# Triangle layers: the output norm's root broadcast, multiply and residual add moved one step later, and to a place between the gate's projection and the centring

### What does this kernel compute?

```python
xn = _ln(_gn(x), norm_scale, norm_bias)                 # 256 x 256 positions, 32 channels
left  = (xn @ Wl + bl) * mask * sigmoid(xn @ Wlg + blg)  # 64 channels
right = (xn @ Wr + br) * mask * sigmoid(xn @ Wrg + brg)
out_gate = sigmoid(xn @ Wog + bog)
out = _banded_ingoing(left, right, 4)                   # 9 shifted products
out = _ln(out, out_norm_scale, out_norm_bias) * out_gate
x = x + out @ Wo + bo
```

### What was edited?

The planner puts each `bc3` pair in step `at + 1` and no longer `at`. On each of the three engines that the diff edits, the work moves from the end of a step to an earlier place: in the numbering and on TensorE behind the gate's projection and ahead of the centring, on VectorE ahead of the residual add of `y2`. ScalarE, GpSimd and the sync engine keep their code and follow the table. The last pair now has a step of its own (81).

```diff
                 for n in blk[::2]:
-                    steps[at]["bc3"] += [n, n + 1]
+                    steps[at + 1]["bc3"] += [n, n + 1]
                     at += 2 if at < 69 else 1
...
                     for k in st["lt"]:
                         fill(7, (l, "lt", k))
+                    for n in st["bc3"]:
+                        fill(bc3_bank(n), (l, "bc3", n))
                     for n in st["a3"]:
...
                         for n in st["a3"]:
                             project(l, "og", n, w_og, 4, flip=1)
+                        for n in st["bc3"]:
+                            rows, i = rstd_rows(l, "root3", n)
+                            cg = 64 * (i % 2)
+                            b = bc3_bank(n)
+                            wait_bank(b, (l, "bc3", n))
+                            nc.tensor.matmul(bank[b][:, :], sel3[cg:cg + 64, i // 2, :], rows[cg:cg + 64, :],
+                                             start=True, stop=True).then_inc(full[b], 1)
+                        for n in st["a3"]:
                             for p in range(2):
                                 wait_bank(p, (l, "c3", n, p))
...
                         for part in st["left"]:
                             left_side(l, part)
+                        for n in st["bc3"]:
+                            b = bc3_bank(n)
+                            v.wait_ge(full[b], use[l, "bc3", n])
+                            v.wait_ge(free[2], use[l, "y1", n])
+                            nc.vector.tensor_tensor(xn_unit(n), xn_unit(n), bank[b][:, :], ALU.mult).then_inc(free[b], 1)
                         for n in st["y2"]:
```

More of the change, by code:

```diff
@@ L786, in numbering @@
                         fill(band_bank(t), (l, "band", t))
-                    for n in st["bc3"]:
-                        fill(bc3_bank(n), (l, "bc3", n))
                     for b in st["root1"]:
@@ L1126, in _ @@
                             band(l, t)
[L1127 to L1133, removed]
             @block.scalar
@@ L1385, in _ @@
                             band(l, t)
[L1386 to L1390, removed]
                         for n in (STEPS[s - 1]["bc3"] if s else []) + (st["bc3"] if s == len(STEPS) - 1 else []):
```

### What does the profiler show before the change?

One profiled execution on the slowest core, in us unless ns is written; L12 is line 12 of the kernel. 1 busy time (PEld: TensorE's weight loads), 2 busy tenths in 40 slices (PEclk: granted clock), 3 DMA queues, 4 the chain that ended last, 5 costly groups with the idle time before them and its releaser, 6 DMA issues.

```text
span 2934.4 us, 37812 instructions
## 1 busy us (share of the span) xinstructions
PE 2367.4 (81%) x13018; PEld 745.2 (25%) x13018; DVE 2323.1 (79%) x2039; ACT 1853.2 (63%) x2534; POOL 2052.1 (70%) x1194
## 2 busy tenths in 40 slices
PE   4889888898888977578888788888878888887886
PEld 1243122442224321122222222222222222222221
DVE  5555565555656544369999999999999999999997
ACT  3534556345563434377877777787777778777773
POOL 2454234442445422259999999999999999999998
PEclk9999999999999988789999999999999999999997
DMA  4798315984149854767776776777677777777774
GB/s 162 227 329 256 108 45 188 332 279 124 59 148 322 288 165 124 164 151 174 181 187 165 186 175 176 181 181 185 169 186 176 179 176 181 186 171 183 178 176 113
DMA packets 257980, 538.30 MB, mean 183 GB/s; under 512 B 39624, under 2 KB 150992, under 8 KB 256896
## 3 DMA queue, kind: packets, MB, share of 16 engines
q1 hardware_dynamic: 230896, 469.09, 58.7%
q0 software_dynamic: 19040, 64.24, 7.7%
q10 hardware_dynamic: 7856, 2.56, 0.5%
HBM read 396.46 MB, written 139.33 MB: 183 GB/s over the span
## 4 chain that ended last, share of the span: by engine, by line
DVE 25%; issue 18%; PE 12%; ACT 11%; DMA 4%; SPq 2%; POOL 1%; ACTq 0%; DVEq 0%; POOLq 0%
DVE m_hs L473 12%; DVE m_pb L468 11%; ACT m_da L410 4%; PE m_pb L304 2%; DMA t_tile<-band_out 2%; ACT L366 1%; ACT m_act L358 1%; ACT L352 1%; PE t_bank L1016 1%; PE t_bank L1026 1%; PE m_py L284 1%; PE m_misc L242 1%; PE t_bank L1091 1%; SPq L908 1%; PE m_py L277 1%
## 5 line engine op out<-in xcount | busy, mean ns | idle before, releaser
L486 POOL TENSOR_TENSOR m_hs<-m_hs,m_cs 128x1024 f32<-128x1024 f32 x512 | 1200.2, 2358 | 129.0 <-DVE m_hs L473 129.0
L473 DVE TENSOR_TENSOR_SCAN m_hs<-m_da,m_pb 128x1024 f32<-128x1024 f32 x416 | 951.2, 2286 | 18.9 <-ACT m_da L410 4.5
L304 PE MATMUL m_pb<-m_dtx,late 64*128 64x512 f32 x1664 | 501.4, 676 | 234.3 <-DVE m_hs L473 226.8
L468 DVE TENSOR_TENSOR m_pb<-m_pb,m_bs 128x1024 f32<-128x1024 f32 x416 | 502.6, 1208 | 9.1 <-PE m_pb L304 8.8
L410 ACT ACTIVATE m_da<-m_dtb,m_a_neg 128x1020 f32<-128x1020 f32 x416 | 466.6, 1143 | 3.7 <-DVE m_hs L473 1.0
L1484 POOL TENSOR_TENSOR t_xc<-t_xc,big 128x512 f32<-128x512 f32 x96 | 120.3, 1270 | 335.5 <-DVE big L1390 335.3
L304 PEld LDWEIGHTS m_pb<-m_dtx,late 64*128 64x128 f32 x1664 | 155.4, 200 | 556.5 <-DVE m_hs L473 319.4
L284 PE MATMUL m_py<-m_hs,late 128*32 128x512 f32 x2048 | 277.0, 613 | 8.5 <-POOL m_hs L486 8.5
L1362 DVE SCALAR_TENSOR_TENSOR t_xc<-t_bank,t_vec,t_xc 128x512 f32<-128x512 f32 x96 | 72.0, 750 | 245.2 <-PE t_bank L1052 245.2
L1247 ACT ACTIVATE t_sq<-t_bank 128x512 f32<-128x512 f32 x192 | 106.6, 598 | 220.6 <-PE t_bank L1091 220.5
L1260 ACT ACTIVATE t_gate<-t_bank,t_small 128x512 f32<-128x512 f32 x192 | 121.4, 683 | 192.5 <-PE t_bank L1026 192.4
(11 more groups left out here) (160 smaller groups left out, 3849.9 us busy)
## 6 DMA issues: line engine op xcount, KB each, us to landing
m_dtb<-dt_rows SPq DMA_DIRECT2D x512, 512.0 KB, 5.7
late<-right_factor POOLq DMA_DIRECT2D x102, 512.0 KB, 5.9
right_factor<-t_tile SPq DMA_DIRECT2D x192, 256.0 KB, 3.6
t_tile<-band_out SPq DMA_DIRECT2D x183, 256.0 KB, 3.9
band_out<-t_vwin SPq DMA_DIRECT2D x48, 512.0 KB
band_out<-t_vwin SPq DMA_DIRECT2D x48, 480.0 KB
dt_rows<-m_dt SPq DMA_DIRECT2D x64, 256.0 KB, 4.6
t_xc<-in_x_cm SPq DMA_DIRECT2D x4, 2048.0 KB, 14.5
```

Of the source, the lines that this page charges most:

```text
L304: m = nc.tensor.matmul(pb[s % 2][:, half(n)], spread[rows, dg, :], dtx[par][rows, half(q)], start=True, stop=True)
L468: nc.vector.tensor_tensor(products, products, bs[q][:, :], ALU.mult).then_inc(u_done, 1)
L473: nc.vector.tensor_tensor_scan(hs[:, g % H_RING, :], decays, products, 0.0, ALU.mult, ALU.add).then_inc(h_ready, 1)
L486: nc.gpsimd.tensor_tensor(hs[:, g % H_RING, :], hs[:, g % H_RING, :], cs[q][:, :], ALU.mult).then_inc(hc_ready, 1)
```

### How fast was the old version?

| What | Value |
| --- | --- |
| time, median of three runs | 2934.1 us (2933.53 to 2937.6) |
| the profiled execution: time, span | 2936.21 us, 2934.4 us |
| mean granted TensorE clock | 0.938 |
| busy: TensorE, VectorE, GpSimd, ScalarE | 81%, 79%, 70%, 63% |
| L1390, VectorE multiply, x96 | 669 to 690 ns each, first at 263.2 us, last at 1223.6 us |
| chain that ended last: VectorE, issue, TensorE, ScalarE, DMA | 25%, 18%, 12%, 11%, 4% |

### Faster or slower?

Change in run time: -0.33%.

| | before | after |
| --- | --- | --- |
| time, median of 22 runs each | 2937.4 us | 2928.61 us |
| ratio to before, with its 95% interval | | 0.9967 (0.9956 to 0.9979) |
| the profiled execution: time, span | 2936.21, 2934.4 us | 2931.37, 2929.6 us |
| first, second, third triangle layer | 377.0, 382.1, 453.2 us | 387.9, 392.0, 424.9 us |
| the Mamba layer and the end | 1693.5 us | 1696.0 us |

The account below looks back on a forecast made before the run. The prediction took the third layer to be held by tile loads issued behind stores, with TensorE's centring waiting for tiles. Its terms, -16 - 13 + 3 = -26 us, gave 2908 us, between 2892 and 2925.

Parts of the forecast that it names:

- The queue's order as the reason: Third layer, sync queue: tile loads go out only behind a finished pair's stores; a step later they stand ahead of them.
- The size of that gain, 16 + 13 = 29 us: Third layer: 16 us back from its longer last part, another 13 us from TensorE's 41.7 us of waits for tiles.
- the forecast 16: Third layer, first to eighth pair's adds: 16 us back of the 32 us it takes beyond the second layer.
- the forecast 13: TensorE's 41.7 us of waits for tiles, which reach over the later steps too: another 13 us back.
- Half of the excess over the second layer: Third layer's last part, 121.0 us against 89.0 in the second: half of the 32 us more expected back, 16 us.
- The price in the first two layers, 3 us: New-root steps, first two layers: the broadcast's 2.20 us moves where TensorE is the limit; 0.5 us for each of six.
- The way to the other side: Loads slow by DRAM contention, nothing back, 2.20 us lost at nine roots: +20 us, 2954 us; slower by over 0.2%: 0.06.

### Why the prediction missed

**The main cause of the outcome.** The change gains 28.3 us in the third layer and loses 20.9 us in the first two (profiles). In the third layer the sync queue had to issue the eight stores of a finished pair of units before the next tile loads; they now come behind those loads. In the first two layers, which store nothing there, the moved broadcasts left TensorE idle in three steps of each layer, where they had filled its wait for ScalarE at no cost; these six steps lost 13.3 us. Moving only the stores of the kernel before one step back in the queue gave 2897.65 us (ratio 0.986); the change in the third layer alone gave 2906.69 us (0.9895); the change with three pairs of each of the first two layers put back into the gaps gave 2914.96 us (0.9915); the whole change gives 2928.61 us (0.9967).

**The queue's order as the reason: right.** The prediction said that loads stand behind stores in the third layer and that a step later they would not. Two steps with one pair's stores fell from 15.25 to 10.12 us, and the waits of TensorE for tiles from 41.7 to 16.5 us (1040 to 1240 us of the span). With only the stores moved in the queue the third layer took 419.5 us, 33.7 less than before.

**The size of that gain, 16 + 13 = 29 us: right in sum, with luck.** The third layer gave 28.3 us. From the first to the eighth pair it was 19.4 us (121.0 to 101.6) for the forecast 16, and the rest 8.9 for the forecast 13. "Half of the excess over the second layer" was a guess; the two parts erred to opposite sides. The 28.3 us are also what is left after 5.9 us that the third layer lost in its own three emptied gaps, a term that the forecast didn't have (steps of 9.39, 9.52 and 9.42 us, where 7.65, 6.87 and 7.92 us were measured with only the stores moved). And the agreement within 1 us says little: the third layer of the change took 422.5 to 431.6 us in the profiles of five kernels that share it.

**The price in the first two layers, 3 us: wrong, and this is the step that failed.** It was 20.9 us. The prediction had seen that TensorE had time for a broadcast while ScalarE made a root, and that this would be lost, but took 0.5 us for each of six steps without a row for it. The direction of this term was right and its size was not. The runs showed, in its place:

- 1.1 to 2.7 us at a step, not 0.5: 2.06, 1.07 and 2.59 us in steps 62, 70 and 76 of the first layer, 2.28, 2.67 and 2.58 us in the second, 13.3 us in all. At steps 70 and 76 1.0 to 1.1 us of it is the overlap given up, and the rest TensorE's clock. Step 70 shows both: the gap is 2.76 us in either layer, but in the first the granted clock stayed at 1.00 and the step took 7.94 us (6.87 before), while in the second it fell and the step took 9.54 us. In the stretch of 16 us around this second step the granted clock fell from 1.00 to 0.89, and with the gap filled by repeated matmuls it was 1.00 again. The three stretches, before, after, and with the gap filled (columns: stretch, length, busy us and instructions of TensorE, its weight loads, VectorE, ScalarE and GpSimd, granted clock, DMA share, GB/s):

```profile
726.00:742.00 16.00, 14.21 (x112) 3.18 (x112) 9.52 (x15) 11.59 (x20) 4.25 (x4) 1.00 0.30 99
```

```profile
744.00:760.00 16.00, 12.46 (x100) 2.77 (x96) 7.58 (x12) 9.12 (x16) 5.01 (x4) 0.89 0.22 68
```

```profile
750.00:766.00 16.00, 14.53 (x156) 3.61 (x160) 7.05 (x12) 11.29 (x19) 4.56 (x4) 1.00 0.30 93
```

- One of the three steps, 62, makes no root: there ScalarE is late for another reason, and the step lost 2.06 and 2.28 us. With the pairs of all three steps put back at their old place in the first two layers, those layers took 763.9 us, 16.1 of the 20.9 us less.
- 2.8 us at the end of each of the two layers, which the prediction didn't look at. In the second TensorE stands 2.48 us there until VectorE has freed the bank that the output projection needs.
- 3.6 us in the first layer and 0.4 in the second lie ahead of unit 14 and aren't explained. In the second layer this part took 273.6 to 281.3 us in the profiles of four kernels in which it is the same, so 0.4 us says nothing. In the first it took 272.0 to 274.9 us in three profiles with the broadcasts at the old place and 275.6 to 278.8 us in four with the new, so some of the 3.6 us may be the change's.

The Trainium skill, page "TensorE: Matmul & The Clock Gate", section "Part 1: The HAM clock gate (the "warmup" mystery)", says that the full rate is something that activity keeps released and that only the half and the full rate occur. The trace agrees as far as it goes: the same eight matmuls take 1.09 us or 1.98 us, and values between, as 1.47 us, stand where a slow stretch begins or ends.

**The way to the other side** was a loss of 20 us, the 2.20 us of a pair's broadcasts lost in full at nine roots, with no gain from the loads. The first two layers did lose 20.9 us, but that the numbers meet is luck: 13.3 us came from six steps, two of them without a root, and where a step lost 2.6 or 2.7 us, 1.6 of them were the clock. Its condition, that nothing comes back from the loads, did not hold.

The Trainium skill, page "DMA: Bandwidth & Descriptors", section "🔬 Anatomy of one DMA — SWDGE (gpsimd) path", says that a DMA's wait on a semaphore is spent by the sequencer that issues it. The sync queue of this case agrees: the first of the pair's two adds on GpSimd ended at 1122.00 us, the first of the eight stores went out at 1122.01 us, and the tile loads only behind them at 1126.85 us, 0.05 us after the last store.

What stays open: how the first layer came to lose 3.6 us ahead of unit 14, and why the clock fell behind some of the gaps and not behind others of the same length. With the queue's order alone the third layer gained 33.7 us, 5.4 more than with the change, and its three emptied gaps cost 5.9 us; what else differs there is smaller than the spread between profiles.

### What carries over to other kernels?

- In a queue that works in order, an issue that waits for late data should stand behind those that are ready. Try that by moving the issues in the queue alone before the computation is moved: here this gave 43 us by the medians, and the change that moved the computation with it 9.
- Work that costs nothing because it stands in another engine's wait isn't free to move. Look up the gap behind each of its places; price the move as its full time (here 1.1 us for a pair) plus what the emptied gap may do to TensorE's clock (here 1.6 us where it fell).
- A change for the sake of one layer belongs in that layer's table only.

### What did the runs show of the hardware?

- Short gaps were enough to bring TensorE's clock down, but not each time. With the broadcasts in them (0.45 to 0.65 us left) the matmuls behind kept their speed in all six steps; with the gaps emptied (2.58 to 2.76 us) they slowed down in five of six. With one extra set of projections the two gaps of 1.90 us had slow matmuls behind them and those of 1.83 and 1.84 us had not; with three sets in, 0.17 us or less was left in four steps, and none slowed down.
- The fall doesn't come at a fixed place. Behind the gap of 2.76 us in the second layer the next eight matmuls still took 1.06 us and the eight after those 1.98 us; behind the gap of 2.70 us at step 76 of the first layer the next eight already took 1.94 us.
- At step 62 extra matmuls right ahead of the gap of 2.58 us didn't settle it: with three extra sets the eight matmuls behind it took 1.07 us in the second layer and 1.80 us in the first; with one extra set it took 1.07 us in both.
- Two broadcast matmuls that read different halves of the partitions and write different banks take 1.16 us as a pair when nothing parts them, and 2.20 us when the second waits for its bank.
- The two output projections, 16 matmuls of 64 by 32 of the array, took 0.86 us for a repeated set, though a single set takes about 1.0 us from its start to the next group.
